# Score matmuls of an attention block: 64 array rows for each head of a pair, opposite halves side by side

### What does this kernel compute?

```python
def attn(x, Wq, Wk, Wv, Wo):              # per batch b, head h, D = 8
    scores = einsum('bhqd,bhkd->bhqk', q, k) / sqrt(8)
    scores += -abs(pos_k - pos_q) * 2.0 ** (-8 * (h + 1) / 16)   # causal: -inf for k > q
    return einsum('bhqk,bhkd->bhqd', softmax(scores), v) @ Wo.T

def ffn(x, gate_w, expert_w):
    onehot = one_hot(argmax(x @ gate_w.T))
    return x + einsum('bsef,bse->bsf', einsum('bsh,efh->bsef', x, expert_w), onehot)

mod = silu(c) @ wmod                      # sa, ca, ga, sb, cb, gb; |ga|, |gb| at least 0.25
x = x + ga * attn(layernorm(x) * (1 + ca) + sa)
x = x + gb * ffn(layernorm(x) * (1 + cb) + sb)
```

### Which lines change?

Each head of a pair gets 64 rows: 48 of products, 6 of position, 8 of mask, 2 for the maximum (pass A reads the first 54). `k_stack` has half the columns and needs no zeros. Pass B of one half and pass A of the other are issued alternately, matmul by matmul. Pass B has one matmul for a key tile over all its later queries: four a head with 1280 columns, not seven. The exponential takes 512, 384 and 384 columns a step, not 512, 512 and 256. The value matmuls follow the same tiles, in three of six steps and not five; GpSimd zeroes the diagonal blocks of both heads of a pair together, two tiles after the second step and two after the third. The first two pairs are placed by four matmul groups of 128 rows, not six of 96, and VectorE copies a part of them. The mask splits a diagonal block in three parts, not eight.

```diff
-    R_HEAD = 48
-    R_BIAS = 2 * R_HEAD
-    R_MAX = R_BIAS + 12
-    R_MASK = R_MAX + 4
-    R_END = R_MASK + 7
+    R_HEAD = 64
+    R_BIAS = 48
+    R_MASK = R_BIAS + 6
+    R_MAX = R_MASK + 8
...
-    BSTEP = [[(t, t, 128, 128 * t) for t in range(TT)],
-             [(0, 1, 384, 0), (2, 3, 128, 384)],
-             [(1, 2, 256, 0)]]
+    BSTEP = [[(0, 512, 0)], [(1, 384, 0)], [(2, 256, 0), (3, 128, 256)]]
     ASTEP = [[(3, 512, 0)], [(2, 384, 0), (0, 128, 384)], [(1, 256, 0)]]
-    WIDTH = [512, 512, 256]
+    WIDTH = [512, 384, 384]
...
-    VALUES = [[(0, 1, 256, 512)], [(0, 3, 128, 768), (2, 3, 128, 896)], [(1, 2, 256, 1024)],
-              [(0, 0, 128, 0), (1, 1, 128, 128)], [(2, 2, 128, 256), (3, 3, 128, 384)]]
+    VALUES = [[(0, 512, 0)], [(1, 384, 0)], [(2, 256, 0), (3, 128, 256)]]
...
-        u, step = divmod(3 * (g - LAG - 1) + k - 2, 6)
+        u, step = divmod(3 * (g - LAG) + k - 6, 6)
...
-            nc.gpsimd.memset(k_stack[0][0:R_BIAS, :].bitcast(f32), 0.0).then_inc(k_cleared[0], 1)
...
-                    if k == 0 and 0 <= g - LAG < NP:
+                    if k >= 1 and 0 <= g - LAG < NP:
                         pair = g - LAG
+                        c = 2 * (pair % 2)
+                        if k == 1:
+                            pool.wait_ge(b_emptied, 6 * pair + 4)
+                            diag = probs[:, pair // 2 % 2, c:c + 2, :, 0:128].rearrange("p h t q -> p (h t) q")
+                        else:
+                            pool.wait_ge(b_emptied, 6 * pair + 6)
+                            diag = probs_late[:, pair // 2 % 2, c:c + 2, :]\
+                                .rearrange("p h (t q) -> p (h t) q", t=2)[:, :, 0:128]
...
-            def pass_a(g, k, par):
+            def pass_a(g, k, half, only):
...
+                par, n = 1 - half, 6 * g + 2 * k + half
+                rows = slice(R_HEAD * par, R_HEAD * par + R_MASK)
...
-            def pass_b(g, k, par):
+            def pass_b(g, k, half, only):
...
+                par, n = half, 6 * g + 2 * k + half
+                rows = slice(R_HEAD * par, R_HEAD * par + R_HEAD)
...
+                for i, (t, cols, at) in enumerate(BSTEP[k]):
+                    if (i == 0) != (only == 0):
+                        continue
+                    at_t = pair * T + 128 * t
+                    done = nc.tensor.matmul(bank_of_b(n)[:, at:at + cols], k_stack[b % 2][rows, at_t:at_t + 128],
+                                            q_stack[b % 2][rows, at_t:at_t + cols], start=True, stop=True)
+                    if i == len(BSTEP[k]) - 1:
+                        done.then_inc(b_filled, 1)
+
+            def scores(g, k, half):
+                for only in range(2):
+                    pass_b(g - LAG, k, half, only)
+                    pass_a(g, k, half, only)
...
                 if step == 0:
-                    pe.wait_ge(b_emptied, 12 * u + 10)
+                    pe.wait_ge(zeroed, 4 * u + 3)
...
                 if step == 2:
-                    pe.wait_ge(b_emptied, 12 * (u + 1))
-                if step == 3:
                     pe.wait_ge(zeroed, 4 * (u + 1))
...
-                pass_b(g - LAG, k, 0)
-                pass_a(g, k, 0)
+                scores(g, k, 0)
                 if value_step(g, k):
                     values(*value_step(g, k))
-                pass_b(g - LAG, k, 1)
-                pass_a(g, k, 1)
+                scores(g, k, 1)
```

More of the change, by code:

```diff
@@ L29, with adaln_block @@
 from contextlib import ExitStack
-def adaln_block(nc, x, wqT, wkT, wvT, woT, gwT, ewT, cT, wmod, qbias, qmask, krows, place, ident, identb, causal,
-                order, out):
+def adaln_block(nc, x, wqT, wkT, wvT, woT, gwT, ewT, cT, wmod, qrows, krows, place, ident, identb, causal, order, out):
     f32, bf16, i32 = mybir.dt.float32, mybir.dt.bfloat16, mybir.dt.int32
@@ L64, in adaln_block @@
     AB, BB = 3, 2
-    PW = 1280
-    BSTEP = [[(t, t, 128, 128 * t) for t in range(TT)],
-             [(0, 1, 384, 0), (2, 3, 128, 384)],
-             [(1, 2, 256, 0)]]
+    BSTEP = [[(0, 512, 0)], [(1, 384, 0)], [(2, 256, 0), (3, 128, 256)]]
     ASTEP = [[(3, 512, 0)], [(2, 384, 0), (0, 128, 384)], [(1, 256, 0)]]
-    WIDTH = [512, 512, 256]
-    P_AT = [0, 512, 1024]
+    WIDTH = [512, 384, 384]
     SIDE = {(7, 2): [("norm2", 1)], (0, 0): [("gate", 2)], (0, 2): [("gate_onehot", 2)],
@@ L174, in adaln_block @@
         order_sb = sb("order_sb", [128, E])
-        place_sb = sb("place_sb", [128, EARLY, 3, 3, R_BIAS], bf16)
+        place_sb = sb("place_sb", [128, EARLY, 2, 3, 128], bf16)
         c_sb, c_exp, c_silu = sb("c_sb", [D, B]), sb("c_exp", [D, B]), sb("c_silu", [D, B])
@@ L194, in adaln_block @@
         q_stack = [sb(f"q_stack{i}", [128, PAIRS * T], bf16) for i in range(2)]
-        k_stack = [sb(f"k_stack{i}", [128, 2 * PAIRS * T], bf16) for i in range(2)]
+        k_stack = [sb(f"k_stack{i}", [128, PAIRS * T], bf16) for i in range(2)]
         v_aug = sb("v_aug", [128, 2, TT, H, 32])
@@ L200, in adaln_block @@
         maxT = sb("maxT", [8, 2, T], bf16)
-        probs = sb("probs", [128, 2, 4, PW])
+        probs = sb("probs", [128, 2, 4, 2, 512])
+        probs_late = sb("probs_late", [128, 2, 4, 512])
         headsT = sb("headsT", [128, T])
@@ L249, in adaln_block @@
         placed_by_act = sem("placed_by_act")
+        placed_by_dve = sem("placed_by_dve")
         loaded_mod = sem("loaded_mod")
@@ L258, in adaln_block @@
         v_cleared = sem("v_cleared")
-        k_cleared = [sem(f"k_cleared{i}") for i in range(2)]
         experts_ready = sem("experts_ready")
@@ L326, in rows @@
             def rows(i):
-                sp.dma_start(q_stack[i][R_BIAS:R_MAX, :], qbias).then_inc(loaded_rows[i], 16)
-                sp.dma_start(q_stack[i][R_MASK:R_END, :], qmask).then_inc(loaded_rows[i], 16)
-                sp.dma_start(k_stack[i][R_BIAS:R_END, :], krows).then_inc(loaded_rows[i], 16)
+                for par in range(2):
+                    at = R_HEAD * par
+                    sp.dma_start(q_stack[i][at + R_BIAS:at + R_MAX, :], qrows[par]).then_inc(loaded_rows[i], 16)
+                    sp.dma_start(k_stack[i][at + R_BIAS:at + R_HEAD, :], krows[par]).then_inc(loaded_rows[i], 16)
             def store_parts(b, s):
@@ L348, in fetch_parts @@
                 sp.wait_ge(parts_stored[s], 16 * len(RUNS) * (b + 1))
-                if s == 1 and b < 2:
-                    sp.wait_ge(k_cleared[b], 1)
                 first = EARLY if b == 0 else 0
                 for par in range(2):
-                    at, base = R_HEAD * par, PAIRS * T * par * s
+                    at = R_HEAD * par
                     src = scratch[b, s, 64 * par + DH * first:64 * par + 64]
-                    sp.dma_start(st[at:at + R_HEAD, base + first * T:base + PAIRS * T]
+                    sp.dma_start(st[at:at + R_BIAS, first * T:PAIRS * T]
                                  .rearrange("r (j t) -> r j t", t=T), src.rearrange("(j d) n t -> (d n) j t", d=DH))\
@@ L394, in _ @@
                             pair = (4 * n + c) // 2 % PAIRS
-                            at = R_MAX + 2 * (c % 2)
+                            at = R_HEAD * (c % 2) + R_MAX
                             dst = q_stack[n // QUADS % 2][at:at + 2, pair * T:(pair + 1) * T]
@@ L452, in _ @@
             nc.gpsimd.memset(v_aug[:, 1, :, :, DH + 1:32], 0.0).then_inc(v_cleared, 1)
-            nc.gpsimd.memset(k_stack[1][0:R_BIAS, :].bitcast(f32), 0.0).then_inc(k_cleared[1], 1)
             pool.wait_ge(loaded_experts, 16)
@@ L461, in _ @@
                 for k in range(3):
-                    if k == 0 and 0 <= g - LAG < NP:
+                    if k >= 1 and 0 <= g - LAG < NP:
                         pair = g - LAG
[L464 to L470, removed]
+                        c = 2 * (pair % 2)
[6 more added lines that the diff above has]
+                                .rearrange("p h (t q) -> p (h t) q", t=2)[:, :, 0:128]
+                        nc.gpsimd.affine_select(out=diag, in_=diag, compare_op=ALU.is_ge, fill=0.0, base=0,
                                                     pattern=[[0, TT], [1, 128]], channel_multiplier=-1)\
@@ new lines, in pass_a @@
+                rows = slice(R_HEAD * par, R_HEAD * par + R_MASK)
+                if only == 0:
+                    if g == EARLY or (g > EARLY and pair == 0):
+                        if k == 0 and half == 0:
+                            pe.wait_ge(stacked[b % 2], 16 * 4 * (b // 2 + 1))
+                    if pair == 0 and k == 0 and half == 0:
+                        pe.wait_ge(loaded_rows[b % 2], 16 * 4)
+                    if g < EARLY and k == 0:
+                        if g == 0 and par == 1:
+                            pe.wait_ge(placed_by_dve, 2)
+                        else:
+                            pe.wait_ge(placed_by_act, 2 if g == 0 else 4 + 2 * par)
+                    if n >= AB:
+                        pe.wait_ge(a_emptied, n - AB + 1)
@@ new lines, in pass_a @@
```

(105 more changed lines are left out.)

### What does the profiler show before the change?

One profiled execution on the slowest core, in us unless ns is written; L12 is line 12 of the kernel. 1 busy time (PEld: TensorE's weight loads), 2 busy tenths in 40 slices (PEclk: granted clock), 3 DMA queues, 4 the chain that ended last, 5 costly groups with the idle time before them and its releaser, 6 DMA issues.

```text
span 277.7 us, 6222 instructions
## 1 busy us (share of the span) xinstructions
PE 231.4 (83%) x2175; PEld 126.9 (46%) x2177; DVE 191.7 (69%) x812; ACT 135.9 (49%) x269; POOL 100.0 (36%) x174
## 2 busy tenths in 40 slices
PE   6963916798988989779999998899999878887691
PEld 2631403254545455554554645555455544443540
DVE  4652618677999767777988677888978771156366
ACT  2150201385766767545775556577465558810200
POOL 5333050671352663243346632412323151443000
PEclk9997895999999999986999999999999999999688
DMA  5606950186200177100405560113000011300011
GB/s 156 165 28 237 194 165 26 48 196 181 59 4 4 60 183 191 30 2 1 155 2 172 172 116 2 40 20 137 4 1 2 1 41 22 135 2 0 0 38 38
DMA packets 16458, 21.04 MB, mean 76 GB/s; under 512 B 1728, under 2 KB 13400, under 8 KB 15960
## 3 DMA queue, kind: packets, MB, share of 16 engines
q1 hardware_dynamic: 16428, 20.65, 26.7%
HBM read 13.15 MB, written 7.36 MB: 74 GB/s over the span
## 4 chain that ended last, share of the span: by engine, by line
PE 55%; DVE 18%; DMA 9%; issue 7%; SPq 5%; ACT 3%; POOL 3%; DVEq 0%; ACTq 0%
PE v_bank L651 13%; PE b_bank L627 11%; PE a_bank L604 9%; PE side L507 7%; PE e_bank L521 6%; DVE scored L940 4%; DMA parts_scratch<-parts 3%; SPq L338 3%; DVE result L1043 3%; DMA ew_in<-ewT 2%; DVE normed L887 2%; PE side L569 2%; PE side L541 2%; PE side L564 2%; DVE stats L854 2%
## 5 line engine op out<-in xcount | busy, mean ns | idle before, releaser
L940 DVE CUSTOM_DVE_ANT_0 scored<-a_bank,causal_sb 128x512 bf16<-128x512 f32 (+3 forms) x256 | 113.8, 488 | 36.6 <-PE a_bank L604 35.6
L792 ACT ACTIVATE probs<-b_bank 128x512 f32<-128x512 f32 x178 | 89.2, 527 | 49.2 <-PE b_bank L627 48.8
L604 PE MATMUL a_bank<-k_stack,q_stack 108*128 108x512 bf16 (+3 forms) x256 | 67.8, 311 | 17.2 <-DVE maxima L940 11.6
L470 POOL TENSOR_SCALAR_AFFINE_SELECT probs<-probs 128x512 f32<-128x512 f32 x64 | 40.9, 650 | 72.7 <-ACT probs L792 72.5
L627 PE MATMUL b_bank<-q_stack,k_stack 119*128 119x128 bf16 (+2 forms) x414 | 62.7, 247 | 3.5 <-DMA q_stack<-maxT 2.1
L651 PE MATMUL v_bank<-probs,v_aug 128*32 128x128 f32 (+1 forms) x1024 | 51.9, 309 | 0.6
L627 PEld LDWEIGHTS b_bank<-q_stack,k_stack 119*128 119x128 bf16 (+1 forms) x414 | 30.5, 98 | 42.0 <-ACT probs L792 20.5
L604 PEld LDWEIGHTS a_bank<-k_stack,q_stack 108*128 108x128 bf16 x256 | 23.0, 100 | 29.9 <-DVE maxima L940 16.6
L651 PEld LDWEIGHTS v_bank<-probs,v_aug 128*32 128x32 f32 x1024 | 23.1, 109 | 20.3 <-issue 15.9
L521 PE MATMUL e_bank<-masked,ew_sb 128*128 128x512 f32 x48 | 26.0, 626 | 1.5 <-DVE masked L1002 0.9
L940 DVE DVE_READ_ACCUMULATOR2_ANT maxima<- 128x1 f32 x256 | 21.2, 83 | 0.0
(11 more groups left out here) (127 smaller groups left out, 269.5 us busy)
## 6 DMA issues: line engine op xcount, KB each, us to landing
parts_scratch<-parts SPq DMA_DIRECT2D x8, 384.0 KB, 2.6
chosen<-onehot_scratch SPq DMA_DIRECT2D x3, 1024.0 KB, 6.4
q_stack<-parts_scratch SPq DMA_DIRECT2D x6, 384.0 KB, 5.2
k_stack<-parts_scratch SPq DMA_DIRECT2D x6, 384.0 KB, 5.2
parts_scratch<-parts SPq DMA_DIRECT2D x8, 256.0 KB, 2.7
parts_scratch<-parts SPq DMA_DIRECT2D x8, 128.0 KB, 3.1
q_stack<-maxT SPq DMA_DIRECT2D x64, 2.0 KB
out<-result SPq DMA_DIRECT2D x3, 256.0 KB, 2.3
```

Source lines behind the costliest of these rows:

```text
L470: nc.gpsimd.affine_select(out=diag, in_=diag, compare_op=ALU.is_ge, fill=0.0, base=0, pattern=[[0, TT], [1, 128]], channel_multiplier=-1)\
L604: last = nc.tensor.matmul(a_bank[n % AB][:, at:at + keys], q_stack[b % 2][0:R_MAX, q0:q0 + 128], k_stack[b % 2][0:R_MAX, k_at:k_at + keys] ...
L792: nc.scalar.activation(probs[:, u % 2, 2 * (g % 2) + par, P_AT[k]:P_AT[k] + WIDTH[k]], bank_of_b(n)[:, 0:WIDTH[k]], ACT.Exp).then_inc(b_em ...
L940: last = nc.vector.tensor_tensor_reduce(out=scored[:, n % 4, at:at + keys], in0=a_bank[n % AB][:, at:at + keys], in1=causal_sb[:, T - keys:T],
```

### How fast was the old version?

| | before |
|---|---|
| median of 3 runs (lowest, highest) | 279.14 us (278.87, 281.21) |
| profiled execution: its time, its span | 279.49 us, 277.7 us |
| busy: TensorE, its weight loads | 231.4 us (83%), 126.9 us (46%) |
| busy: VectorE, ScalarE, GpSimd | 191.7 us (69%), 135.9 us (49%), 100.0 us (36%) |
| chain that ended last: TensorE, VectorE, DMA | 55%, 18%, 9% of the span |
| mean granted clock | 0.948 |

### What happened to the run time?

The edit cost 5.0% of the run time.

The changed kernel takes 294.15 us (median of 4 runs, 292.75 to 294.92) against 280.17 us for the kernel before in the same series; ratio 1.0503, 95% interval 1.0444 to 1.0562. It is slower, where 261 us was forecast.

A forecast was written before the change was run, and what follows sets the result against it. It took TensorE's order of work as the bound, VectorE close behind: 17 us saved in the long stage (178 to about 161), perhaps 1 us in the drain, start and end unchanged, giving 261 us, range 250 to 273.

The forecast's parts named there:

- matmuls on opposite halves run side by side: Score matmuls on TensorE: opposite row halves overlap, taking 0.6 us a head off, about 34 us over 28 pairs.
- the long stage, in which both passes run, shrinks from 178 to about 161 us: Stage from 52 to 230 us: TensorE's saving, less a tenth allowed for idle, leaves about 161 us, 17 us saved.
- its 145 us for TensorE: Long stage: the time TensorE was said to need without the 34 us of overlapped score matmuls.
- its 125 us for VectorE's reductions: Long stage: VectorE's 256 score reductions at 488 ns each, which the change doesn't touch.
- of 1.2 us a pair about 0.6 reaches the end: Long stage: 1.2 us a pair goes from TensorE, about 34 us over 28 pairs; 17 us is saved.
- the drain gives 1 us: Drain from 230 to 245 us, ScalarE busy for 11.31 of 15 us: perhaps 1 us gained.
- the start stays: Start of the kernel, before the long stage: no change in time expected.
- The named way to a slower end: Halves don't overlap, value lumps and later zeroing leave VectorE waiting some 0.2 us a pair: about 285 us; slower 0.09.

### Why was the prediction wrong?

The main cause of the measured 5%: TensorE's granted clock. The changed kernel's score matmuls use 54 or 64 of the array's 128 rows, and the clock fell from a mean of 0.948 to 0.845 (from 29 to 91 us at 1.2 GHz). The number of rows alone is enough. The kernel before with its score matmuls cut to 54 and 64 rows (leaving out part of the contraction), and nothing else changed, took 322 us at a clock of 0.788, beside 280.5. The changed kernel with both passes on the same half, so that nothing overlaps, took 321 us at 0.795; reading all rows again, with zeros for the other head, it took 287 us (280.92 to 291.16; 0.934 in its profiled run). Side by side, the halves win back about 27 us of that loss (321 to 294), but not all of it.

So the change has three parts, each measured. Fewer and wider matmuls, lumps of value matmuls and later zeroing, without halves: 1 to 2% on the kernel before, 3 to 6 us. Half the rows: from 287 to 321 us. The overlap: back to 294 us.

Point by point:

- That matmuls on opposite halves run side by side, which no trace of before showed: right. Their records start 0.01 us apart, against 0.23 us on the same half, and each is as long as one alone.
- That the long stage, in which both passes run, shrinks from 178 to about 161 us: this is the step that failed. It counted the columns taken off TensorE at the clock of before, 0.98. The stage took 191 us at 0.86. In six quads (two pairs each) that had the full clock in both traces the time went from 75.93 to 73.03 us; in the nine whose clock fell, from 106.21 to 123.36. Some 3 of these 17 us are a longer wait for the rows of maxima that pass B needs, in one quad (3.86 us, 0.77 before), which the kernel with all rows has too. Two readings behind the 161 us were off as well, without bearing on the outcome: its 145 us for TensorE is the length of the stage less 34 us, idle time included (its busy time of 162.92 us less 34 is 129), and its 125 us for VectorE's reductions adds up instructions that overlap (their row has 113.8 us busy).
- That of 1.2 us a pair about 0.6 reaches the end: too much even at the full clock. With all rows and no overlap those six quads take 75.69 us, with the overlap 73.03, so the overlap is worth 0.22 us a pair. TensorE waits more instead: in the six quads its busy time falls from 68.43 us before to 59.71, and its idle time rises from 7.50 to 13.32. The waits before pass B's weight loads, first the kernel before (60 to 220 us), then after (60 to 230 us), total, count, longest:

```profile
PEld b_bank L627 <- ACT probs L792: 18.8, 53, 1.1
```

```profile
PEld b_bank L631 <- ACT probs L798: 35.4, 48, 1.7
```

  Two banks go back and forth between TensorE and ScalarE, and these rows read as if most of what TensorE gains is spent waiting for them; no run took that wait away. The two quads with the projection and the second norm, whose chain runs in part through VectorE, even grew (14.79 to 15.53, 14.80 to 15.26 us); with all rows and nothing side by side they take 15.85 and 15.80 us, so the halves aren't the reason. Measured on the kernel before, the whole change brings 0.24 us a pair in the six quads, but only 0.12 in the five later ones (65.61 to 64.44 us). With these figures over 28 pairs, the 5.0 us won at the start and the 3.1 us more of waiting for maxima, the kernel would have taken some 272 to 275 us at the full clock: an estimate, which no run shows.
- That the drain gives 1 us: it lost 5.2 (20.78 to 25.97 us), at a clock of 0.67. With idle matmuls put in, one at each of five places of a quad, the clock was 1.00 there and it took 21.11 us.
- That the start stays: it gained 5.0 us. TensorE's wait of 5.4 us for the constant rows of the key stack is gone. The kernel that reads all rows again, with zeros in its key stack, starts as early (38.68 us to the first maxima split, 39.34 in the changed kernel, 44.38 before), so leaving out the zeroing isn't the reason; no run separates the loads from the placing.
- The named way to a slower end, lumps and zeroing without overlap at 285 us: not the reason. A kernel that has just that (all rows, nothing side by side, lumps and zeroing as changed) took 286.52 us (280.92 to 291.16), so the price was about right, but the halves do overlap. The way that came true, a lower clock, was not among those named.

What stays open: a kernel with overlapping halves and the full clock throughout was not found. One idle matmul at five places of a quad brought 289.25 us at a clock of 0.909, but each lies on TensorE's path with its 0.20 us; two brought 299.03 us, at clocks of 0.941 to 0.948 in three of four runs. Why half the rows lower the clock in some stretches and not in others stays open too.

### What carries over to other kernels?

A saving on TensorE that uses fewer rows of the array has to be priced at the clock that it leaves, not at the clock of the profile before: look at the granted clock first in the new trace, and compare stretches that have the same clock in both, to see what the change itself is worth. A contraction padded with zero rows can be the faster one. And of columns taken off an engine that exchanges a few banks with others, most can come back as waits, as here, so the gain to expect is what the chain keeps (here 0.22 us of 1.2 a pair).

### What was not expected of the hardware?

The rows that a matmul addresses bear on TensorE's clock, though not on its length at a given clock: with 54 or 64 rows a 512-column score matmul took 0.39 us at the full clock, with 108 it took 0.38. Kernel before, timeline of TensorE:

```profile
198.10 0.38 PE L604 MATMUL a_bank<-k_stack,q_stack 108*128 108x512 bf16 x1
```

The rows needn't hold anything: in the kernel with all rows again half of the key stack is zeros. The Trainium skill, page "TensorE: Matmul & The Clock Gate", section "What's actually happening", says that the clock follows how busy TensorE has been. The runs here differ from that as a reader would take it: busy for 81% of the span at 0.795 with half the rows, for 80% at 0.934 with all of them, with the same matmuls and columns on TensorE. With half the rows the clock stayed at 0.50 for a whole quad of 19.6 us through which TensorE's busy time was unbroken.

But half the rows don't lower the clock everywhere, and the rest of TensorE's work seems to matter. The kernel after, a quad with expert matmuls, which read 128 rows, and the next one without (busy times of the expert bank alone):

```profile
core 0: us, PE busy (x) PEld busy (x) DVE busy (x) ACT busy (x), PEclk, DMA share, GB/s
165.41:180.94 15.53, 2.25 (x4) 0.59 (x4) 0.00 (x0) 0.69 (x1) 1.00 0.36 66
180.94:196.09 15.15, 0.00 (x0) 0.00 (x0) 0.00 (x0) 0.00 (x0) 0.66 0.11 36
```

Of its quads from 58 us on, the six with expert matmuls stand at 0.89 to 1.00 and the seven without at 0.66 to 0.83. The idle matmuls, with which the clock rose, read 128 rows too. It is no rule: the kernel before with 54 and 64 rows keeps 1.00 in a quad without expert matmuls (218.93 to 230.32 us) and stands at 0.54 in one with them (165.84 to 187.96 us). No run changes the expert matmuls alone, so this stays a reading of the traces.
